# A four-stage graph network with layer norms on eight cores: one product tile, bias rows, one kernel sum and the order of layer three

## The diff under test

The first tile of M gets a bank of its own (`FIRST_M_BANK`) and is multiplied in two halves around `degrees`, `xw(1, 0)` and `spread_degrees`; its split goes to that place too, and the row banks in `OWN` are permuted. In layer two (`layer == 2` in the code) the bias matmuls of rows 2 and 3 are put between the products. For group 1 the rectified rows are made by one VectorE operation where ScalarE and GpSimd made them, and the sum of both kernels by four VectorE operations of 128 columns each where VectorE and GpSimd used one of 512 columns each. The lists of layer three are reordered on all engines.

```diff
-        WIDE_ORDER = (... [("M", 0, 0), ("M", 0, 1), ("M", 0, 2), ("G", 1, 0), ("G", 1, 1), ("M", 0, 3), ("G", 1, 2), ("G", 1, 3)]
+        WIDE_ORDER = (... [("M", 0, 1), ("M", 0, 2), ("G", 1, 0), ("M", 0, 3), ("G", 1, 1), ("G", 1, 2), ("G", 1, 3)]
-        OWN = [bank[1], bank[2], bank[3], bank[4]]
+        OWN = [bank[2], bank[4], bank[3], bank[1]]
# TensorE
+                    if (g, b) == (0, 3):                    # in spread
+                        eng.wait_ge(prod_used, 2 * T + 1)
             def turn_k(g):
-                eng.wait_ge(k_done, g + 1)
                 eng.wait_ge(tr_used, ...)
                 for b in ROWS:
+                    eng.wait_ge(k_done, 1 if g == 0 else b + 2)
...
             xw(0, 3)
+            product(2, 0, triangle=False, some=range(2))
             degrees()
             xw(1, 0)
+            product(2, 0, triangle=False, some=range(2, T))
             spread_degrees()
             xw(1, 1)
...
-            lay_bias(2, 0)
-            for b in ROWS:
-                mix(2, 0, b)
+            lay_bias(2, 0, (0, 1))
+            mix(2, 0, 0)
+            mix(2, 0, 1)
+            lay_bias(2, 0, (2,))
+            mix(2, 0, 2)
+            lay_bias(2, 0, (3,))
+            mix(2, 0, 3)
...                                                        # the same for group 1
-            product(2, 0, triangle=False)
+            turn_h(1, 0)
+            product(2, 1, triangle=False)
             turn_half_distances(0)
             grams(LANG, 0)
-            turn_h(1, 0)
             turn_h(1, 1)
-            product(2, 1, triangle=False)
+            product(2, 2, triangle=False)
             turn_gram(0)
             turn_h(1, 2)
             turn_h(1, 3)
-            product(2, 2, triangle=False)
             yt(GRAV, 1, 0)
-            yt(GRAV, 1, 1)
             product(2, 3, triangle=False)
             spread_norm_column(0)
+            yt(GRAV, 1, 1)
...
             u_product(0, 0)
+            turn_k(0)
             u_product(0, 1)
-            turn_k(0)
+            ku(0, 0)
             u_product(0, 2)
-            ku(0, 0)
+            ku(0, 1)
             u_product(0, 3)
             grams(GRAV, 1)
-            ku(0, 1)
+            ku(0, 2)
             yt(LANG, 1, 0)
-            ku(0, 2)
...
-            u_product(1, 0)
+            u_product(1, 0, range(2))
             turn_gram(1)
-            u_product(1, 1)
+            u_product(1, 0, range(2, T))
+            u_product(1, 1, range(2))
             spread_norm_column(1)
+            u_product(1, 1, range(2, T))
             u_product(1, 2)
+            u_product(1, 3)
             turn_k(1)
-            u_product(1, 3)
             for b in ROWS:
                 ku(1, b)
# ScalarE
+            def first_product_hi():
+                eng.wait_ge(prod_done, 2 * T + 1)
+                eng.activation(m_hi[:, 0, :], FIRST_M_BANK[:, :], ACT.Copy, scale=M_SCALE).then_inc(mhi_done, 1)
...
             root_of("lang", 1)
-            rectify(1)
             u_split(1, 0)
-            deviations("K", 0, 3)
+            output(0, (0, 1))
             u_split(1, 1)
-            root_of("ln3", 0)
             u_split(1, 2)
+            u_split(1, 3)
             turned_split(kt_hi[:, :], "K", 1, K_SCALE)
-            output(0, (0, 1))
-            u_split(1, 3)
# VectorE
+            eng.wait_ge(mhi_done, 1)
+            eng.scalar_tensor_tensor(out=m_lo[:, 0, :], in0=FIRST_M_BANK[:, :], scalar=M_SCALE, in1=m_hi[:, 0, :],
+                                     op0=ALU.mult, op1=ALU.subtract).then_inc(prod_used, 1)
             eng.wait_ge(db_done, 1)
...
+            def rectified_rows(g):
+                eng.wait_ge(sum_ready, g + 1)
+                eng.wait_ge(kl_done, g)
+                eng.scalar_tensor_tensor(out=tiles(a_l[:, :]), in0=tiles(diag[:, :]), scalar=0.0,
+                                         in1=bcast_mid(adj_off[:, :], G), op0=ALU.max, op1=ALU.mult).then_inc(al_ready, 1)
...
-                if g > 0:
-                    eng.wait_ge(k_done, g)
-                eng.tensor_tensor(tiles(k_l[:, :]), tiles(a_l[:, :]), bcast_last(coef[:, g, 1, :], P),
-                                  ALU.mult).then_inc(kl_done, 1)
+                if g == 0:
+                    ...
+                else:
+                    eng.wait_ge(kg_done, g + 1)
+                    eng.wait_ge(pe_tr, tr_at("K", g - 1) + 1)
+                    eng.memset(held[:, 0:1], 0.0)
+                    for b in ROWS:
+                        c = slice(b * P, (b + 1) * P)
+                        eng.scalar_tensor_tensor(out=k_sb[:, c], in0=a_l[:, c], scalar=coef[:, g, 1, b:b + 1],
+                                                 in1=k_g[:, c], op0=ALU.mult, op1=ALU.add).then_inc(k_done, 1)
...
             norms_of_lang(1)
-            gravity_degrees(1)
+            whole_gram(1)
+            rectified_rows(1)
             refine_lang(1)
-            whole_gram(1)
+            u_rest(1, 0)
             scale_lang(1)
             lang_kernel(1)
...
# GpSimd
-            for g in range(NG):
-                gravity_rows(g)
-                lang_rows(g)
-                gravity_kernel(g)
-                both_kernels(g)
+            gravity_rows(0)
+            lang_rows(0)
+            gravity_kernel(0)
+            both_kernels(0)
+            gravity_rows(1)
+            gravity_kernel(1)
```

More of the change, by code:

```diff
@@ L248, in gnn_kernel @@
         prod_used = sem("prod_used")
+        mhi_done = sem("mhi_done")
         w_hi = sem("w_hi")
@@ L347, in gnn_kernel @@
         assert NGA % XA == 1
-        DEG_BANK = bank[1]
+        DEG_AT = slice(2 * T, 3 * T)
         RS_LINKS, DG_LINKS = 5, 10
@@ L380, in gnn_kernel @@
         SHIFT_BANK = bank[6]
+        FIRST_M_BANK = bank[1]
         XW_BANK = [bank[2], bank[4], bank[3], bank[7], bank[0], bank[6], bank[7], bank[5]]
-        OWN = [bank[1], bank[2], bank[3], bank[4]]
+        OWN = [bank[2], bank[4], bank[3], bank[1]]
         LATE = [bank[1], bank[2], bank[5], bank[7]]
@@ L415, in gnn_kernel @@
         WIDE_ORDER = ([("G", 0, j) for j in range(T)] + [("L", 0, j) for j in range(T)]
-                      + [("M", 0, 0), ("M", 0, 1), ("M", 0, 2), ("G", 1, 0), ("G", 1, 1), ("M", 0, 3), ("G", 1, 2), ("G", 1, 3)]
+                      + [("M", 0, 1), ("M", 0, 2), ("G", 1, 0), ("M", 0, 3), ("G", 1, 1), ("G", 1, 2), ("G", 1, 3)]
                       + [("U", 0, b) for b in ROWS] + [(kind, 1, j) for kind in "LU" for j in range(T)])
@@ L618, in product @@
                 if k == 2:
-                    if 0 in some:
+                    if d > 0:
                         wide_free(wide_at("M", 0, d))
-                    dst = WIDE("M", 0, d)
+                    dst = WIDE("M", 0, d) if d > 0 else FIRST_M_BANK
                 else:
@@ L630, in product @@
                 if T - 1 in some:
-                    last.then_inc(prod_done if k < 2 else pe_wide, 1)
+                    last.then_inc(pe_wide if k == 2 and d > 0 else prod_done, 1)
             def degrees():
@@ L636, in degrees @@
                 for t in range(T):
-                    last = eng.matmul(DEG_BANK[:, t:t + 1], a_sum[:, t * P:(t + 1) * P], ones[:, 0:1],
+                    last = eng.matmul(FOUND_BANK[:, DEG_AT.start + t:DEG_AT.start + t + 1], a_sum[:, t * P:(t + 1) * P], ones[:, 0:1],
                                       start=True, stop=True)
@@ L686, in spread @@
                     eng.wait_ge(xwlo_done, G * g + b + 1)
-                    if g == 1 and b >= 2:
+                    if (g, b) == (0, 3):
+                        eng.wait_ge(prod_used, 2 * T + 1)
+                    elif g == 1 and b >= 2:
                         eng.wait_ge(t_added[1], added_at("A", b - 2) + 1)
@@ L702, in shift, with lay_bias @@
                            start=True, stop=True).then_inc(pe_shift, 1)
-            def lay_bias(layer, g):
+            def lay_bias(layer, g, some=ROWS):
                 eng.wait_ge(bias_done, layer)
-                for b in ROWS:
+                for b in some:
                     if layer == 2:
@@ L713, in lay_bias @@
                     elif b < 2:
-                        h_made(eng, 0, b)
+                        h_made(eng, 0, (3, 0)[b])
                     else:
@@ L753, in wide_free @@
                 else:
-                    h_made(eng, 0, n + 1)
+                    h_made(eng, 0, 3 - n)
             def yt(which, g, j):
@@ L784, in grams, with u_product @@
                 last.then_inc(pe_gram, 1)
-            def u_product(g, b):
-                eng.wait_ge(wide_used, wide_at("M", 0, T - 1) + 1)
-                wide_free(wide_at("U", g, b))
+            def u_product(g, b, some=range(T)):
+                if 0 in some:
+                    eng.wait_ge(wide_used, wide_at("M", 0, T - 1) + 1)
+                    wide_free(wide_at("U", g, b))
                 c = slice(b * P, (b + 1) * P)
-                for d in range(T):
+                for d in some:
```

(101 more changed lines are left out.)

## The program it belongs to

```python
# x: (64, 128, 512), adj: (128, 128), four W of (512, 512)
x = layernorm(x + ada_gcn(x, weight=adj, bias0))       # graph from top-k similarity, degrees
x = layernorm(x + einsum('bnf,nm->bmf', x, adj * adj) + bias1)
x = layernorm(x + einsum('bnf,nm->bmf', x, adj * adj) + bias2)

def ada_gcn(xn, weight, bias):
    A = where(topk_mask, mean_sim, 0)                  # 512 x 512
    deg = A.sum(axis=0)
    An = dinv[:, None] * A * dinv[None, :]
    return einsum('sd,sbl->dbl', An, einsum('nbl,lo->nbo', xn, weight)) + bias

def layer3(h):                                         # "layer three"
    z_l, z_g, v = h @ W_lang.T, h @ W_grav.T, h @ W_V.T
    A_l = maximum(zn_l @ zn_l.T, 0) * adj_off          # row-normalised z_l; adj_off: adj, no diagonal
    A_g = exp(-d2(z_g) / (2 * sigma**2)) * adj_off
    K = w_l * A_l / deg(A_l) + (1 - w_l) * A_g / deg(A_g)
    return (K @ v) @ W_O.T
x = layernorm(x + layer3(x))
```

## Where the time went without the edit

| | |
|---|---|
| median time | 316.2 us |
| the profiled execution's own time | 316.12 us |
| its span (slowest core) | 314.2 us |
| spans of the eight cores | 309.7 to 314.2 us |
| mean granted TensorE clock of the cores | 0.967 to 0.974 |
| busy: TensorE / VectorE / ScalarE / GpSimd | 86% / 71% / 56% / 46% |
| TensorE busy, 160 to 170 us; granted clock | 5.67 us of 10; 0.87 |
| TensorE busy, 170 to 180 us; granted clock | 9.62 us of 10; 0.79 |
| TensorE busy, 290 to 300 us; granted clock | 7.25 us of 10; 0.86 |

### Its profile

The page is one execution under the profiler, slowest core; times in us unless marked ns, Lnnn a source line. Parts: engine busy times, 40 slices in busy tenths (PEclk is TensorE's granted clock), DMA queues, the critical chain, the costliest instruction groups (busy, mean ns, idle before and its releaser), DMA issues. The chain is left out here.

```text
span 314.2 us, 5740 instructions; the slowest of 8 cores (309.7 to 314.2 us)
## 1 busy us (share of the span) xinstructions
PE 270.6 (86%) x2088; PEld 181.2 (58%) x2088; DVE 223.4 (71%) x562; ACT 176.9 (56%) x383; POOL 143.9 (46%) x196
## 2 busy tenths in 40 slices
PE   0277999999999999999976998989899879989680
PEld 0155777777777779997664453534467334636330
DVE  0797899899899634978878689558666563475664
ACT  1645766766766675934786466848724412342353
POOL 2355668777767794347948722460001210010421
PEclk9995999999999999999996999999999999999987
DMA  6987456456445321017000000000000000000033
GB/s 146 336 248 280 138 150 244 143 152 242 144 134 161 111 76 62 2 15 257 0 3 0 1 2 1 0 2 0 0 3 0 0 2 0 2 0 2 0 134 134
DMA packets 7579, 26.12 MB, mean 83 GB/s; under 512 B 896, under 2 KB 1024, under 8 KB 5632
## 3 DMA queue, kind: packets, MB, share of 16 engines
q1 hardware_dynamic: 7552, 25.76, 25.0%
HBM read 23.66 MB, written 2.10 MB: 82 GB/s over the span
## 5 line engine op out<-in xcount | busy, mean ns | idle before, releaser
L538 PE MATMUL bank<-arena 128*128 128x512 f16 (+3 forms) x256 | 71.5, 305 | 3.6 <-DVE arena L1418 3.6
L979 ACT ACTIVATE arena<-bank 128x512 f16<-128x512 f32 x64 | 38.0, 594 | 28.6 <-PE bank L530 28.6
L540 PE MATMUL bank<-arena 128*128 128x384 f16 (+1 forms) x192 | 53.4, 278 | 0.0
L543 PE MATMUL bank<-arena 128*128 128x384 f16 (+1 forms) x192 | 53.3, 277 | 0.0
L530 PE MATMUL bank<-ident,y_f 128*128 128x128 f32 x256 | 40.9, 287 | 14.0 <-POOL y_f L2149 14.0
L541 PE MATMUL bank<-arena 128*128 128x128 f16 x256 | 50.0, 221 | 0.0
L1389 DVE TENSOR_REDUCE ss<-t_sb 128x8 f32<-128x1024 f32 x32 | 38.9, 1214 | 15.1 <-ACT t_sb L968 15.1
L1418 DVE TENSOR_TENSOR arena<-bank,arena 128x512 f16<-128x512 f32 x64 | 42.5, 681 | 7.2 <-ACT arena L979 7.2
L530 PEld LDWEIGHTS bank<-ident,y_f 128*128 128x128 f32 x256 | 31.6, 148 | 15.1 <-issue 12.6
L541 PEld LDWEIGHTS bank<-arena 128*128 128x128 f16 x256 | 25.4, 99 | 13.3 <-issue 1.4
L517 PE MATMUL bank<-arena 128*128 128x512 f16 (+1 forms) x100 | 31.2, 328 | 1.6 <-DVE wg_both L1961 0.8
(11 more groups left out here) (300 smaller groups left out, 659.0 us busy)
## 6 DMA issues: line engine op xcount, KB each, us to landing
o_sb<-x_turned SPq DMA_DIRECT2D x3, 1024.0 KB, 6.9
t<-x_turned SPq DMA_DIRECT2D x3, 1024.0 KB, 6.1
wg_both<-x_turned SPq DMA_DIRECT2D x3, 1024.0 KB, 5.4
wl_both<-x_turned SPq DMA_DIRECT2D x3, 1024.0 KB, 5.5
h_sb<-x_turned SPq DMA_DIRECT2D x3, 1024.0 KB, 5.2
arena<-x_own SPq DMA_DIRECT2D x2, 1024.0 KB, 8.3
h_sb<-x_turned SPq DMA_DIRECT2D x2, 512.0 KB, 7.3
o_sb<-L_gnn_W_grav SPq DMA_DIRECT2D x1, 1024.0 KB, 6.0
```

Of the source, the lines that this page charges most:

```text
L538: last = eng.matmul(S_BANK[t][:, r], hi[:, c], hi[:, r], start=first, stop=False)
L540: eng.matmul(S_BANK[t][:, off], hi[:, c], lo[:, off], start=False, stop=False)
L543: last = eng.matmul(S_BANK[t][:, off], lo[:, c], hi[:, off], start=False, stop=False)
L979: eng.activation(xn_part(q, HI, b), XT_BANK[n % len(XT_BANK)][:, :], ACT.Copy).then_inc(xnhi_done, 1)
```

## A guess before measuring

The prediction took TensorE to set the pace from the degrees to the last product, with short waits. Its terms, 2.6 + 1.3 + 2.4 - 0.8 = 5.5 us, gave 310.7 us, range 308.3 to 313.8 us.

## Timing with the edit

Run time went down by 3.4%.

The changed kernel took 305.37 us (median of 4 runs, 304.62 to 305.80) against 316.12 us (median of 4); the ratio is 0.9656, 95% interval [0.9634, 0.9677]. That is 10.8 us less, twice the 5.5 us that were forecast.

What follows compares the result with a forecast made beforehand.

Steps and rivals of the forecast that it cites:

- the term for the bias rows and the middle: Layers two and three: new orders may shorten or lengthen 5.4 us of waits for VectorE's rests; 0.8 us taken off the gain.
- The degrees: Gaps of 1.44 and 2.13 us around the degrees: filled by the moved tile of M, 2.6 us gained, plus 1.3 for clock.
- 1.3 us for the clock: Around the degrees: filled gaps keep the clock mostly up, some 2 us, counted as 1.3 for catching up with graph splits.
- late splits with a lowered clock behind them: Layer three: TensorE waits for late VectorE splits, several places of 1.5 us, ending at about 317.5 us; chance of slower 0.07.
- The end: Last U product fills the 2.75 us wait for GpSimd's kernel sum, VectorE's shorter sum comes earlier; 2.4 us gained.

## Looking back

### Why the prediction was half of the gain

The direction was right and the size was not: 5.5 us forecast, 10.8 us measured (316.12 to 305.37 us). The main cause of the outcome is that TensorE waits half as long. On the slowest cores its idle time between the count of the found entries, just ahead of the degrees, and its last product fell from 17.1 to 8.2 us; the tile of M that was moved filled 2.7 us of it, in two gaps of 1.44 and 2.13 us around the degrees. Most of the unexpected gain is the order of work on TensorE, ScalarE and VectorE in the middle of layer three (tiles of M, Y products, norm column, first U products): with it alone put back the kernel took 309.03 us, 3.6 us more by the ratios.

**The failed step is the term for the bias rows and the middle.** The prediction took 0.8 us off for them, reasoning that TensorE would arrive sooner at the same VectorE work. The two parts gave 5.6 us instead: 3.6 us for the middle and 2.0 us for the bias rows. With the bias rows of each group laid together again the kernel took 307.80 us, and TensorE waited 0.80 and 0.55 us for VectorE at the third and fourth row of group 0. The reasoning took VectorE's load as what sets the waits. What set them was the place of VectorE's work in its list. VectorE was busy for 20.2 of 33 us there (from 225 to 258 us) and stood idle for 3.4 us between two waits of TensorE. The last tile of M needed a bank whose reading stood behind the Gram sums; the norm column stood behind that tile; the rest of the next Y product stood behind the norm column. By this reading of the lists one misplaced read led to three waits of 1.51, 1.47 and 0.69 us. They stayed when only the tile of M was moved, so less work did not cure them, and they came back to the hundredth when only the order was put back. So the order is shown as the cause; that this one read starts the chain is read from the trace and not run alone. All of this could be read from the kernel before: the waits were in the view, and the bank that each product needs was in the list. The prediction added the waits up and did not ask of each which instruction it was waiting for, and whether the new lists put that one earlier.

**The degrees were overrated.** The step said 2.6 us for the moved tile and 1.3 us for the clock, 0.7 us for meeting the splits of the graph early already taken off. Alone, the move gave 1.6 us (314.81 us). The mechanism was as said: the waits of 1.44 and 2.13 us became 0 and 0.84 us, and the granted clock from 163 to 175 us rose from 0.72 on most cores to 1.00 on most. But 0.9 us went into a longer wait for the first split of the graph (0.39 to 1.30 us), 0.8 us into new waits for splits where the tile had stood, and the clock still fell on 2 of 8 cores. Such a core reached the turn of K 1.7 us later than the others, counted from the found entries. Since the time is that of the slowest core, a clock saved on six cores is not yet saved. In the changed kernel the clock was lowered there on 3 of 8 cores; the prediction asked whether the clock stays up and not on how many cores.

**A new wait took some of it back.** In the changed kernel TensorE's wait ahead of the second Gram product of group 1 grew from 1.42 to 1.95 us. Three other cores lost the clock behind it, which cost each 1.3 us, and two of these three end last (303.4 and 302.9 us); the two cores that lost it at neither place end first (298.5 and 299.7 us), though the cores are also up to 3.6 us apart when they come to the degrees. With the old order of the middle the wait was 1.42 us again and no core lost the clock there. The prediction named this danger, late splits with a lowered clock behind them, as the way to a slower kernel; it came at one place and was smaller than the gain.

**The end came out near its forecast, for a reason only half right.** 2.4 us were forecast; with the whole end as before the kernel took 307.35 us, 1.9 us more. The wait of 2.75 us for GpSimd's sum of the kernels went, as said, and 1.58 us for the two splits of K came, as the prediction had counted. But the prediction named VectorE's shorter sum beside it. With the last U product ahead of the turn of K, that sum is worth nothing that could be measured (304.87 us with the sum on GpSimd again, against 305.37 us). With the shorter sum and the turn of K ahead of the last U product, as before the change, the kernel took 303.97 us, the fastest of all: the last U product then covers the splits, and nothing needs it as a filler.

The parts measured one by one, 1.6, 2.0, 3.6 and 1.9 us, make 9.1 of the 10.8 us. The rest is not assigned. A likely share, argued and not run, is that the moved tile is worth more once the last wait is gone, since its slowest cores lowered the clock twice, behind the degrees and behind the last wait, and in the changed kernel each core lowered it once at most before the turn of K.

### What to carry to other kernels

When a busy engine waits for another, find the one instruction that it waits for and read what stands ahead of it in the other engine's list; here the other engine was idle for more than a third of the time, and the waits were a question of order, not of load. With banks in rotation, the product that comes late in the rotation waits for a read that may stand anywhere in the reader's list, so put reads that free a bank ahead of small work that nobody waits for. When two remedies remove the same wait, try each alone: the second may only bring its own cost. After a reordering, read all waits again on all cores: one that grew from 1.42 to 1.95 us lowered the clock on three cores, the slowest among them.

### What the runs showed of the hardware

The same program with the same waits got different clocks on different cores. With the tile of M moved alone, all eight cores idled 0.84 and 1.31 us around the degrees, and TensorE's granted clock from 163 to 175 us was 1.00 on six cores and 0.86 on two; behind the wait of 2.74 us at the end it fell on six of eight, and from the turn of K to the last product a core took 6.6 us without and 8.0 to 8.3 us with it. The Trainium skill, page "TensorE: Matmul & The Clock Gate", section "What's actually happening", says that the windows in which activity is judged run freely and do not start with the kernel; by that, equal gaps may or may not cost the clock, and the traces of the eight cores agree with it. In the kernel before, waits of 1.44 and 2.13 us with 1.75 us of work between them brought the lower level on all eight cores.

How many cores are hit is not fixed by the waits. In the changed kernel and in the five made from it, TensorE waits the same 0.84 and 1.31 us around the degrees; in the one profiled execution of each, the clock fell there on 3, 0, 6, 4, 3 and 5 of the 8 cores. Behind the wait of 1.95 us, in the five of these six kernels that have it, it fell on 9 of 40 cores, and never on a core that had lost it behind the degrees; behind the same wait at 1.42 us, in the other three kernels, on none of 24.
